# Moving the first shared expert's gate and up matmuls ahead of the router's, and its silu and product ahead of the expert selection

**Profile.** How to read it: one execution, slowest core, us unless ns; L and a number is a source line. 1 busy time by engine, 2 the same in 40 slices (tenths; PEclk the granted TensorE clock), 3 DMA queues, 4 the chain that set the end, 5 groups by cost and what they waited for, 6 DMA issues and landing times. The chain is left out here.

```text
span 964.1 us, 18010 instructions; the slowest of 8 cores (959.6 to 964.1 us)
## 1 busy us (share of the span) xinstructions
PE 876.4 (91%) x6709; PEld 593.3 (62%) x6788; DVE 744.0 (77%) x1582; ACT 524.4 (54%) x671; POOL 401.5 (42%) x465
## 2 busy tenths in 40 slices
PE   4999998999908999999999999999997499999996
PEld 4989997788702444444444444444443377788775
DVE  4888887699988999999999999999994464356323
ACT  3444544788602767787778777767776122222221
POOL 3247443487743323364456443333300623223322
PEclk9999999899956999999999999999999589999999
DMA  6645551396633233323321222122100100000000
GB/s 207 214 154 174 169 166 61 132 336 249 263 134 110 73 122 123 115 80 123 126 67 54 73 78 78 47 72 76 45 6 1 45 1 1 1 1 1 22 1 23
DMA packets 35335, 92.18 MB, mean 96 GB/s; under 512 B 6576, under 2 KB 16688, under 8 KB 35120
## 3 DMA queue, kind: packets, MB, share of 16 engines
q1 hardware_dynamic: 35248, 91.03, 27.7%
HBM read 59.68 MB, written 27.26 MB: 90 GB/s over the span
## 5 line engine op out<-in xcount | busy, mean ns | idle before, releaser
L1014 DVE TENSOR_REDUCE neg_max<-pS 128x2 f32<-128x512 f32 x512 | 342.1, 685 | 25.9 <-PE pS L860 18.5
L959 ACT ACTIVATE probs<-pST,exp_scale 128x1024 f32<-128x1024 f32 x256 | 281.3, 1114 | 128.5 <-PE pST L883 124.2
L860 PE MATMUL pS<-K,Q 128*128 128x512 bf16 x435 | 171.5, 395 | 9.8 <-DVE K L1007 7.4
L897 PE MATMUL pO<-probs,V 128*32 128x256 f32 x2048 | 163.4, 391 | 3.1 <-ACT ot L966 1.5
L883 PE MATMUL pST<-qT,K 128*128 128x256 bf16 x1024 | 154.2, 274 | 8.5 <-issue 4.6
L454 PE MATMUL pc<-band_hi,gray_hi 128*128 128x260 f32 x384 | 111.3, 290 | 16.6 <-POOL gray_lo L272 13.4
L883 PEld LDWEIGHTS pST<-qT,K 128*128 128x128 bf16 x1024 | 99.8, 98 | 39.3 <-issue 3.2
L860 PEld LDWEIGHTS pS<-K,Q 128*128 128x128 bf16 x512 | 49.6, 97 | 103.7 <-DVE neg_max L1014 63.0
L454 PE MATMUL pc<-band_hi,gray_lo 128*128 128x260 f32 x384 | 110.4, 288 | 0.0
L454 PE MATMUL pc<-band_lo,gray_hi 128*128 128x260 f32 x384 | 110.4, 287 | 0.0
L1249 POOL TENSOR_TENSOR prod_lo<-raw,prod_hi 128x512 fp32r<-128x512 f32 x36 | 47.3, 1313 | 129.5 <-ACT prod_hi L1320 129.5
(11 more groups left out here) (274 smaller groups left out, 1743.2 us busy)
## 6 DMA issues: line engine op xcount, KB each, us to landing
xin<-x SPq DMA_DIRECT2D x32, 768.0 KB, 4.5
raw<-qkv_scratch SPq DMA_DIRECT2D x32, 768.0 KB, 4.4
qkv_scratch<-qk SPq DMA_DIRECT2D x16, 1024.0 KB, 5.7
qkv_scratch<-vt SPq DMA_DIRECT2D x16, 512.0 KB, 2.9
K<-k_int SPq DMA_DIRECT2D x248, 16.0 KB, 1.8
gate_raw<-gate_t SPq DMA_DIRECT2D x4, 576.0 KB, 5.4
up_raw<-up_t SPq DMA_DIRECT2D x4, 576.0 KB, 5.4
down_raw<-down_t SPq DMA_DIRECT2D x4, 576.0 KB, 5.3
```

The source lines that it names most:

```text
L860: nc.tensor.matmul(pS[c % 2][:, :, :], Q[r][:, g, qt * P:qt * P + P], K[r][:, g, 2 * h2:2 * h2 + 2, :], start=True, stop=True).then_inc(s_ ...
L897: last = nc.tensor.matmul(pO[32 * j:32 * j + 32, g % 2, :], V[r][:, kt, 8 * (g // 2) + 2 * j + g % 2, :], pr_[g % 2][:, j, kt, :], start=( ...
L959: nc.scalar.activation(pr_[g % 2][:, 2 * h2:2 * h2 + 2, :, :], pST[h2][:, :, :, :], ACT.Exp, scale=esc[:, 0:1]).then_inc(s_exp, 1)
L1014: nc.vector.tensor_reduce(nm[n % 2][:, qt, 4 * g + 2 * h2:4 * g + 2 * h2 + 2], pS[c % 2][:, :, :], AXX, ALU.max, negate=True).then_inc(s_r ...
```

**Starting point.**

- time, median of 3 runs: 965.77 us (965.5 to 966.5)
- profiled execution: its time, its span on the slowest core: 965.85 us, 964.1 us
- span, fastest and slowest core: 959.6 us, 964.1 us
- TensorE busy: 876.4 us, 91% of the span
- VectorE, ScalarE, GpSimd busy: 744.0, 524.4, 401.5 us
- mean granted TensorE clock, slowest core: 0.954
- mixture stage on the slowest core: from about 766 us to 964 us

**Computes.**

```python
def _route(x2d, router_weight, e_bias):
    T = x2d.shape[0]
    scores = jax.nn.sigmoid(x2d @ router_weight.T)
    sc = scores + e_bias[None, :]
    group_scores = jnp.sum(jax.lax.top_k(sc.reshape(T, G, E // G), 2)[0], axis=-1)
    _, gidx = jax.lax.top_k(group_scores, TG)
...
    _, tidx = jax.lax.top_k(masked, K)
    tw = jnp.take_along_axis(scores, tidx, axis=1)
    tw = tw / (jnp.sum(tw, axis=-1, keepdims=True) + 1e-20)
    tw = tw * SCALE
    return (tidx, tw)
...
tidx, tw = _route(x, router_weight, e_bias)
g = jnp.einsum('th,eih->tei', x, gate_w)
u = jnp.einsum('th,eih->tei', x, up_w)
h = jax.nn.silu(g) * u
yo = jnp.einsum('tei,ehi->teh', h, down_w)
combine = jnp.zeros((T, E), tw.dtype).at[jnp.arange(T)[:, None], tidx].add(tw)
routed = jnp.einsum('te,teh->th', combine, yo)
shared = _mlp(hidden_states.reshape(-1, H), sh_gate_w, sh_up_w, sh_down_w)
```

**Patch.** On TensorE, chunk 0's router matmuls are issued after expert 0's gate and up matmuls instead of before them. On ScalarE, expert 0's silu comes ahead of chunk 0's sigmoid. On VectorE, expert 0's product comes ahead of the selection of the top groups, which the comparison of all experts (`beaten`) and its sums (`ranks`) then follow directly. The gate and up matmuls of each chunk's first expert now wait for the low part of the tokens, a wait that the router made before. Chunk 1's router, sigmoid and selection stay where they were.

```diff
--- before.py
+++ after.py
@@ -1309,7 +1309,6 @@
 
                     for k in range(KC):
                         x_high(0, k)
-                    score(0)
 
                     def high(q):
 
@@ -1334,6 +1333,8 @@
 
                                 act.wait_ge(s_prod, q - 1)
                             nc.scalar.activation(sl[q % 2][:, :], pG[q % 2][:, :], ACT.Silu).then_inc(s_silu, 1)
+                            if q == 0:
+                                score(0)
                             if q > 0:
                                 high(q - 1)
                     high(OCH * NE - 1)
@@ -1408,6 +1409,8 @@
                     def gate_up(n, i):
 
                         q = n * NE + i
+                        if i == 0:
+                            pe.wait_ge(s_xl, n * KC + KC)
                         if q >= 2:
 
                             pe.wait_ge(s_silu, q - 1)
@@ -1458,12 +1461,13 @@
                         xn(0, h)
                     for k in range(KC):
                         hT_(0, k)
-                    route(0)
                     for n in range(OCH):
                         for i in range(NE):
                             q = n * NE + i
                             if q != SHARED + 1:
                                 gate_up(n, i)
+                            if q == 0:
+                                route(0)
                             if q == SHARED:
 
                                 down(q - 2)
@@ -1642,7 +1646,6 @@
                     dve.wait_ge(s_cst, 6)
                     dve.wait_ge(s_eb, 16)
                     c = chain(0)
-                    top_groups(0, c)
 
                     for n in range(OCH):
                         for i in range(NE):
@@ -1662,6 +1665,7 @@
                                 dve.wait_ge(s_plo, q - 1)
                             nc.vector.tensor_tensor(prod[q % 2][:, :], src[:, :], pU[q % 2][:, :], ALU.mult).then_inc(s_prod, 1)
                             if q == 0:
+                                top_groups(0, c)
                                 beaten(0, c)
                                 ranks(0, c)
                             if q == 1:
```

**Forecast.** TensorE was taken as the bound, its transpose of the first combine weights waiting 0.70 us for VectorE's chain. Comparison start, 0.5 us earlier to 0.5 later, with a lean to slower, gave 966.2 us, range 964.0 to 968.8.

**After the run.** About level: a run takes 0.37% more time than it did.

The changed kernel takes 969.37 us (median of 10 runs, 966.82 to 971.61) against 965.88 us for the kernel before, timed beside it. The ratio is 1.0037, 95% interval 1.0024 to 1.0050: slower, by 3.5 us. Ratios leave disturbed executions out, so they can differ a little from the quotient of two medians.

A forecast was written before the change was run, and what follows sets the result against it.

The forecast's parts named there:

- Where the router ends, and the clock under it: TensorE, chunk 0: wide matmuls first raise the clock at 770 to 772, so the moved router ends at 773.5 to 774.5.
- the comparison starts 3.87 us after the router's end: VectorE, chunk 0: product and its wait precede selection, so comparison starts at 777.4 to 778.4, 0.5 us earlier to 0.5 later.
- TensorE has the waits to hide this: TensorE, expert 1: its matmuls run partly slow after the reorder, but TensorE's waits hide that; no size given.
- the end moves as the chain moves: Transpose of first combine weights, waiting 0.70 us for VectorE: no TensorE work crosses it, so the end follows VectorE's chain.
- The slower case: Chunk 0's router: clock stays low, router ends at 776.9, comparison starts at 780.8, 2.8 us later; kernel takes 968.6 us.
- The chance of slower: Whole kernel: chance 0.25 of slower by over 0.2%, against 0.62 within 0.2% and 0.13 faster.

**Why the prediction was wrong.**

**The main cause of the outcome.** With expert 0's product ahead of the selection, VectorE's selection and comparison of experts meet GpSimd's reads of SBUF: the low part of expert 0's product and, on the slowest cores, two quantizing operations. The comparison starts at about the same time as before on most cores, but the low part starts 11.4 us after the low part of chunk 0's tokens is ready instead of 12.5 to 13.4. Single steps grow by 0.7 to 1.1 us. TensorE arrives sooner at expert 3 and waits 2.6 to 4.5 us there for a product that sits behind this chain, where it waited 0.2 to 0.4 us. On the two slowest of the eight profiled cores, 4 and 6, the router ended later than on the others, three steps were blocked, and the clock fell to 1.2 GHz in that wait, so that expert 3's gate and up took 5.1 to 5.2 us instead of 3.0. On core 4 the first product with combine weights came 4.3 us later than before: 2.8 us because the weights were late, 1.5 us because of the slow expert 3. With GpSimd's reads taken out of the chain (and expert 0's low part with them) the kernel took 1.0003 (0.9994 to 1.0012) of the time before, against 1.0037 for the change as it is.

**Where the router ends, and the clock under it: right.** The forecast said that wide matmuls first would raise the clock during or just behind expert 0's, so that the router runs at the full rate and ends 7.1 to 8.1 us after the low part of chunk 0's tokens is ready. The router took 2.6 to 2.9 us instead of 5.3; it ended after 7.4 to 7.5 us on six of eight cores, 8.0 on core 4 and 8.1 on core 6.

**That the comparison starts 3.87 us after the router's end, and that the weights then follow as before: wrong, and the first step that failed.** The sum took the steps of VectorE's chain with the lengths that they had before, and put GpSimd at nothing. (Its start of the comparison before, 777.93, is the end of the product; the step started at 777.85, which changes nothing here.) The steps had these lengths because GpSimd's reads fell mostly on the sums, which are not blocked. On six cores the start held (3.8 us behind the router, 11.2 to 11.3 us after the tokens, where the slowest core had 11.4), but comparison and sums took 6.6 us instead of 5.7. On cores 4 and 6 the last steps of the selection were blocked as well, and the comparison started 4.8 and 5.8 us behind the router's end. On core 4 three steps lost 2.6 us together (0.97 + 0.86 + 0.72), and its weights came 2.8 us later than those of the slowest core before (24.4 against 21.6). With two GpSimd operations put on the comparison in the kernel before, and no other change, the weights came 0.7 us later and the kernel took 1.0012 (1.0003 to 1.0021) of its time.

**"TensorE has the waits to hide this", and "the end moves as the chain moves": wrong in what a wait costs.** The forecast treated TensorE's waits as free room. Expert 1's slow matmuls were indeed hidden: on every core TensorE reached expert 3 ahead of the product. But on cores 4 and 6 the clock fell in the wait that was left (4.2 and 4.5 us), and the work behind it took longer: on core 4, 2.2 us more for expert 3, of which 1.5 us reached the first weighted product (it started 3.0 us after the weights were ready instead of 1.5). There the transpose of the weights no longer waited for VectorE. On the six other cores a wait of 2.6 to 3.0 us left expert 3 at 3.0 us. With GpSimd's quantizing moved ahead of the chain, expert 3 took 4.4 us on the five cores whose router ended late; with 12 surplus matmuls in the wait too, it took 3.0 us on the one such core, and its weighted product came 0.5 us sooner. With the surplus matmuls alone, and VectorE's chain as late as ever, the ratio was 1.0011 (1.0003 to 1.0020), but none of the profiled cores had a late router.

**The slower case was named, but with another mechanism.** It was a router that stays at 1.2 GHz and ends 10.5 us after the tokens are ready, for 968.6 us. No core of the profile shows that: the latest router end is 8.1 us. The time, 969.37 us, lies above that case and above the range's 968.8, since 4.3 and 4.6 us on two cores are more than its 2.8. The chance of slower was set low for a time that the slowest of eight cores decides: on six cores the first weighted product came 0.7 to 1.5 us later, and the two others had the longest stage.

**What stays open.** Why the clock rises 4.0 us after expert 0's first matmul on core 2, after 3.2 us on core 0, and only after more than 5 us on cores 4 and 6 was not tried; it decides which cores have the late router. How the 3.5 us divide between the blocked steps and the clock's fall is known only from the profile of one execution (2.8 and 1.5 us on core 4); taking the reads away removes both, and no profile shows a filled wait on a core with three blocked steps.

**What to carry to other kernels.**

Before reordering VectorE's work, look at what GpSimd does in the same microseconds: a chain of small dependent steps can lose its gain to an engine that never waits for it. An engine that arrives sooner at a wait gains nothing, and on TensorE what comes behind the wait can be slower: here after 2.7 us on some cores, and not after 2.96 us on another. Ask for each wait which product ends it, and whether that product sits behind a long chain. Where the slowest of several cores sets the time, forecast the worst core and not the ordinary one.

**What the runs showed of the hardware.**

- VectorE and GpSimd take turns when both read SBUF. A step of 1.22 us (two SBUF inputs) took 2.20 us behind GpSimd's subtraction, which takes 1.28 us alone and took 2.31 us here since it stood behind VectorE's step before; even a `TENSOR_SCALAR` of 0.17 us with one SBUF input took 1.25 us on core 6. The first sum (one SBUF input) kept 1.22 us, and GpSimd's memset beside a step of 1.23 us did not block it. The Trainium skill, page "SBUF — State Buffer", section "Who interferes with whom", says the same of the steps with two inputs, the memset and the sums: a VectorE instruction with two SBUF inputs contends with a GpSimd instruction that reads SBUF and not with one that only writes, a reduction does not contend on this chip, and whoever comes second waits for the whole instruction. The traces agree on this, with the numbers above. The blocked step with one input is a `tensor_scalar`, which the section counts among the operations that can enter a mode with both ports and then contend; no run here shows the mode.
- In the kernel before, TensorE was busy for all of the router's 5.2 us and the granted clock stayed at 0.50. In the changed kernel the router ran at 1.00 on core 4, and 0.7 us behind its end the clock fell to 0.50 for 3.3 us, in the middle of expert 1's unbroken matmuls; on cores 0 and 5 it fell before the router had ended.
- On core 0 of the changed kernel TensorE waited 2.96 us and its next matmuls of 512 columns took 0.39 us, at a granted clock of 1.00. With quantizing moved ahead, core 1 waited 2.71 us and they took 0.63 us. The length of a wait alone does not tell what it costs.
- In one execution of the changed kernel the clock rose between 3.2 us (core 0) and more than 5 us (cores 4 and 6) after the first of the same wide matmuls.
